# A selective-scan mixer over 8 chunks: its loop written out, three buffers in one closed ring, part of one token tile moved from GpSimd to VectorE, and the residual added on TensorE

## The diff under test

1. The loop over pairs of chunks, with register values in its waits, is written out: all chunks are generated with constants. The calls for a list of always-empty turned states and the extra semaphore increments (`wait_held`) go.
2. `h` and `db` go round one ring of three through all chunks.
3. In the slots of states 7 to 14, token tile 2 is left out of GpSimd's product and goes the way of tiles 0 and 1 instead: TensorE turns it into one of the two `hT` banks, which now alternate over three tiles, and VectorE adds it up in a third tile of `y`. At the end VectorE joins this tile with `acc[0]`.
4. The residual goes into the `out` bank as a product of the identity with `x_res`; the bank is copied straight to `x1`, in four pieces rather than two. GpSimd's add goes.
5. The transposes `duT` and their copies, whose result nothing read, go.
6. The input norm is made two chunks ahead, at the end of a chunk (slots 12 to 15), not one ahead at its start; chunks start from -2. The lists of work laid into the slots are ordered anew; `x1` is stored in slot 11, `bc` in slot 13, and the logits are stored from ScalarE's queue.

```diff
+        SPLIT = (7, 8, 9, 10, 11, 12, 13, 14)
+        def tiles_added(s):
+            return VT + 1 if s in SPLIT else VT
...
+        MID = [["uT0", "uT1"], [], ["yT0", "yT1", "yT2", "yT3"], ["out0"],
+               ["out1"], ["out2"], ["out3"], [],
+               ["dti0"], ["dti1"], ["dt0"], ["dt2"],
+               ["xhT0", "xhT1"], ["rt0", "z2"], ["z3"], ["xnT0", "xnT1"]]
+        END = [[], [], ["xi0"], ["xi1"],
+               ["xi2"], ["xi3"], ["z0"], ["bc"],
+               [], ["ct"], ["dt1"], ["dt3"],
+               ["z1"], ["rt1"], [], []]
...
-        def ring(par, s):
-            return (s if par == 1 else NS + s) % 3
-        def reach(par, s):
-            return 2 if par == 1 and s < 2 else 3
+        def ring(q, s):
+            return (q * NS + s) % 3
...
-                with eng.Fori(0, (CHUNKS - 2) // 2) as pair:
-                    chunk(pair * 2 + 1, 1, pair, (1, 1, 1))
-                    chunk(pair * 2 + 2, 0, pair, (1, 1, 1))
+                for q in range(-2, CHUNKS + 1):
+                    chunk(q)
... GpSimd
-                            if post and s == 7:
-                                pool.tensor_tensor(x1[:], xhat[:], x1[:], ALU.add).then_inc(x1_ready, 1)
...
-                        late = h[ring(par, s)][:, :, VT * P:]
+                        first = tiles_added(s)
+                        late = h[ring(q, s)][:, :, first * P:]
... TensorE
-                        for t in range(VT):
+                        for t in range(tiles_added(s)):
+                            n = added(q, s, t)
...
-                                pe.wait_ge(y_added, q * (NS * VT) + ((s - 1) * VT + t + 1))
+                                pe.wait_ge(y_added, n - 2)
                             for i in range(IB):
-                                last = pe.transpose(hT[t][:, i * P:(i + 1) * P], ...
+                                last = pe.transpose(hT[(n - 1) % 2][:, i * P:(i + 1) * P], ...
...
-                        for k in range(GT):
+                        for t in range(tiles_added(s), TT):
...
+                            pe.matmul(bank[:, 0:D], ident[:], x_res[:, k, :], start=True, stop=False)
+                            for j in range(IB):
+                                last = pe.matmul(bank[:, 0:D], du[nxt][:, j, k * P:(k + 1) * P],
+                                                 w_out_sb[:, j, :], start=False, stop=(j == IB - 1))
... VectorE
+                        def join(q):
+                            dve.wait_ge(sum_done, (q + 1) * NS)
+                            dve.wait_ge(y_added, added(q, SPLIT[-1], VT))
+                            dve.tensor_tensor(acc[0][:], acc[0][:], y[:, VT, :], ALU.add).then_inc(joined, 1)
...
+                                if i == 0 and len(adds) > VT:
+                                    add_state(*adds.pop(0))
+                                if i in (1, 3) and adds:
+                                    add_state(*adds.pop(0))
...
+                                if ahead and s == 12 and i == 0:
+                                    moments_in()
+                                if pre and 3 <= s < 7 and i < SPILL:
+                                    tap(s - 3, i)
```

More of the change, by code:

```diff
@@ L154, in mixer_moe @@
         GT = TT - VT
[L155 to L172, removed]
@@ new lines, in mixer_moe, with added_before, added @@
+        assert NS % NBB == 0 and NS % NCC == 0 and NS - 1 not in SPLIT
+        def tiles_added(s):
+            return VT + 1 if s in SPLIT else VT
+        def added_before(s):
+            return sum(tiles_added(k) for k in range(s))
+        NADDED = added_before(NS)
+        assert NADDED % 2 == 0
+        def added(q, s, t):
+            return q * NADDED + added_before(s) + t + 1
+        MID = [["uT0", "uT1"], [], ["yT0", "yT1", "yT2", "yT3"], ["out0"],
+               ["out1"], ["out2"], ["out3"], [],
+               ["dti0"], ["dti1"], ["dt0"], ["dt2"],
+               ["xhT0", "xhT1"], ["rt0", "z2"], ["z3"], ["xnT0", "xnT1"]]
@@ L191, in mixer_moe @@
         OF_POST = ("yT", "out", "xhT", "rt")
[L192 to L215, removed]
+        def flags_of(q):
+            return 0 <= q < CHUNKS, q >= 1, -1 <= q < CHUNKS - 1, q + 2 < CHUNKS
+        def wanted(names, q):
+            units, post, pre, ahead = flags_of(q)
+            return [n for n in names if (post if kind_of(n) in OF_POST else units if kind_of(n) == "uT" else
+                                         ahead if kind_of(n) == "xnT" else pre)]
@@ L217, in wait @@
+        USE = {}
+        in_bank = [0, 0]
+        for q in range(-2, CHUNKS + 1):
+            for name in wanted(ORDER, q):
+                USE[q, name] = len(USE), BANK[name], in_bank[BANK[name]]
+                in_bank[BANK[name]] += 1
         def wait(eng, semaphore, value):
-            if not isinstance(value, int) or value > 0:
+            if value > 0:
                 eng.wait_ge(semaphore, value)
[L222 to L246, removed]
@@ L266, in run @@
-                with eng.Fori(0, (CHUNKS - 2) // 2) as pair:
-                    chunk(pair * 2 + 1, 1, pair, (1, 1, 1))
-                    chunk(pair * 2 + 2, 0, pair, (1, 1, 1))
-                chunk(CHUNKS - 1, 1, CHUNKS // 2 - 1, (1, 1, 0))
-                chunk(CHUNKS, 0, CHUNKS // 2, (0, 1, 0))
-            return run
[L274 to L280, removed]
+                for q in range(-2, CHUNKS + 1):
+                    chunk(q)
@@ L319, in mixer_moe @@
             h = [sb1(f"h{k}", [P, IB, TC]) for k in range(3)]
-            da_side = [sb1(f"da_side{k}", [P, TC]) for k in range(2)]
             carry = sb1("carry", [P, 2, NS, IB])
-            y = sb1("y", [P, VT, DI])
+            y = sb1("y", [P, VT + 1, DI])
             x_res = sb1("x_res", [P, TT, D])
@@ L363, in _, with chunk @@
                         sp.dma_start(dst, src).then_inc(weights_loaded, 16)
-                    def chunk(q, par, pair, flags):
-                        units, post, pre = flags
-                        prev, following = neighbours(q, par, pair)
+                    def chunk(q):
+                        units, post, pre, ahead = flags_of(q)
+                        par = q % 2
                         a = q + 1
[L369 to L374, removed]
+                        p = q - 1
+                        if ahead and q + 2 > 0:
+                            sp.wait_ge(xn_ready, (q + 2) * TT)
+                            sp.dma_start(x_in[:], x_rows[row_of(q + 2)]).then_inc(x_loaded, 16)
                         if post:
                             sp.wait_ge(x1_stored, q * 16)
-                            sp.sem_inc(wait_held, 1)
-                            sp.dma_start(x_res[:], x_rows[prev]).then_inc(xres_loaded, 16)
+                            sp.dma_start(x_res[:], x_rows[row_of(p)]).then_inc(xres_loaded, 16)
                         if units:
                             sp.wait_ge(b_stored, (q + 1) * 16)
[L384 to L390, removed]
+                        for s in range(NS):
+                            if units:
+                                wait(sp, db_ready, q * NS + (s - NBB + 1))
+                                sp.dma_start(bb[s % NBB][:], b_scratch[par, s:s + 1, :].partition_broadcast(P)
+                                             ).then_inc(bb_loaded[s % NBB], 16)
                                 wait(sp, g_ready, q * NS + (s - NCC + 1))
@@ new lines, in chunk @@
+                            if pre and s == 13:
+                                evacuated(sp, q, "bc")
+                                for k in range(NBB):
+                                    wait(sp, bb_loaded[k], q * ((NS // NBB) * 16))
+                                for k in range(NCC):
+                                    wait(sp, cc_loaded[k], q * ((NS // NCC) * 16))
+                                sp.dma_start(b_scratch[1 - par], bc[:]).then_inc(b_stored, 16)
+                            if post and s == 15:
+                                sp.wait_ge(xhat_ready, q * TT)
+                                sp.dma_start(xhat_rows[row_of(p)], xhat[:]).then_inc(xhat_stored, 16)
@@ L465, in _, with chunk @@
                     pool.tensor_scalar(a_sb[:], a_exp[:], -1.0, None, ALU.mult).then_inc(a_ready, 1)
-                    def chunk(q, par, pair, flags):
-                        units, post, pre = flags
+                    def chunk(q):
+                        units, post, pre, ahead = flags_of(q)
+                        par = q % 2
+                        nxt = 1 - par
                         a = q + 1
                         p = q - 1
-                        nxt = 1 - par
+                        c = q + 2
@@ L500, in chunk @@
                                 newton(nt_mid, mv_mid, guess_mid, p * 2 + 2, norm_mid, p * 7 + 1)
+                            if ahead and s == 13:
+                                pool.wait_ge(aggr_in, c * TT + TT)
```

(72 more changed lines are left out.)

346 lines of the change are left out of this document (117 added, 229 removed).

## The computation

```python
x = inputs                                      # (2, 2048, 256)
n = (x - mean(x)) / sqrt(var(x) + 1e-5)         # input norm
xz = n @ W_in                                   # 256 -> 2 x 512
xi, z = split(xz, 2)
u = silu(causal_conv4(xi, conv_w) + conv_b)     # 512 channels
dt_in, Bm, Cm = split(u @ W_x, [256, 272])      # Bm, Cm: 16 states each
dt = softplus(dt_in @ W_dt + b_dt)
A = -exp(A_log)                                 # (512, 16)
# for each channel i and state s, along the tokens t:
#   h[t] = exp(dt[t] * A[i, s]) * h[t-1] + dt[t] * u[t] * Bm[t, s]
#   y[t] = sum over s of h[t] * Cm[t, s], + u[t]
x1 = x + (y * silu(z)) @ W_out                  # residual add
xhat = norm(x1); logits = rms_norm(xhat) @ router.T + bias
out = x1 + experts(xhat, logits)                # second half
```

## Baseline

| | before |
|---|---|
| median of 3 runs | 1509.97 us (1508.85 to 1511.77) |
| the profiled execution | 1507.22 us, span 1505.4 us |
| GpSimd busy, whole span | 1095.2 us (73%) |
| VectorE busy | 1140.0 us (76%) |
| TensorE busy | 1046.1 us (69%) |
| ScalarE busy | 820.4 us (54%) |
| scans, count x mean | 512 x 1269 ns |
| `db` products on GpSimd | 128 x 4530 ns |
| `h * C` products on GpSimd | 128 x 2357 ns |

### Profiler output for the unedited kernel

How to read it: one execution, slowest core, us unless ns; L and a number is a source line. 1 busy time by engine, 2 the same in 40 slices (tenths; PEclk the granted TensorE clock), 3 DMA queues, 4 the chain that set the end, 5 groups by cost and what they waited for, 6 DMA issues and landing times. The chain is left out here.

```text
span 1505.4 us, 19884 instructions
## 1 busy us (share of the span) xinstructions
PE 1046.1 (69%) x5771; PEld 772.1 (51%) x5771; DVE 1140.0 (76%) x1555; ACT 820.4 (54%) x1451; POOL 1095.2 (73%) x522
## 2 busy tenths in 40 slices
PE   4666758858765785776578588565641177999996
PEld 1244445436435544644544464464431166888885
DVE  2098869889986988987798898689806875767664
ACT  3366645846665584675558467556320005767774
POOL 1399998999999899999989999999910042333332
PEclk9878859979986996997689699676675589999999
DMA  2211211131131122113112211211223003555651
GB/s 89 58 49 53 72 52 46 50 103 62 44 111 43 53 74 79 53 53 102 53 42 74 90 51 55 87 53 53 68 70 133 0 0 108 182 185 163 198 151 22
DMA packets 84926, 116.19 MB, mean 77 GB/s; under 512 B 7674, under 2 KB 62180, under 8 KB 84708
## 3 DMA queue, kind: packets, MB, share of 16 engines
q1 hardware_dynamic: 78692, 106.71, 21.9%
q0 software_dynamic: 6144, 8.39, 3.0%
HBM read 101.68 MB, written 13.40 MB: 76 GB/s over the span
## 5 line engine op out<-in xcount | busy, mean ns | idle before, releaser
L965 DVE TENSOR_TENSOR_SCAN h<-dx,carry,db 128x512 f32<-128x512 f32 x512 | 634.1, 1269 | 163.4 <-POOL db L523 72.6
L523 POOL TENSOR_TENSOR db<-du,bb 128x2048 f32<-128x2048 f32 x128 | 579.8, 4530 | 4.4 <-DMA bb<-b_scratch 2.5
L679 ACT ACTIVATE dx<-dt,a_sb 128x512 f32<-128x512 f32 x512 | 347.8, 689 | 358.1 <-DVE h L965 343.1
L532 POOL TENSOR_TENSOR h<-h,cc 128x1024 f32<-128x1024 f32 x128 | 301.6, 2357 | 14.5 <-ACT carry L672 14.3
L798 PE MATMUL hT<-ident,h 128*128 128x128 f32 x1024 | 178.2, 327 | 178.0 <-DVE h L965 121.9
L798 PEld LDWEIGHTS hT<-ident,h 128*128 128x128 f32 x1024 | 144.8, 169 | 242.2 <-issue 112.9
L816 PE MATMUL acc<-ident,h 128*128 128x128 f32 x1024 | 162.8, 312 | 52.4 <-POOL h L532 52.4
L816 PEld LDWEIGHTS acc<-ident,h 128*128 128x128 f32 x1024 | 141.7, 164 | 85.4 <-POOL h L532 60.9
L924 DVE SCALAR_TENSOR_TENSOR y<-hT,c_tok,y 128x512 f32<-128x512 f32 x240 | 174.0, 727 | 11.3 <-PE hT L798 11.3
L1487 POOL DMA_INDIRECT out_dram<-ye,scatter_idx x32 | 51.0, 1594 | 151.2 <-DVE ye L1679 146.3
L899 PE MATMUL mm<-u,w_x_sb 128*128 128x512 f32 (+1 forms) x192 | 97.3, 655 | 11.4 <-ACT u L618 11.4
(11 more groups left out here) (205 smaller groups left out, 1838.3 us busy)
## 6 DMA issues: line engine op xcount, KB each, us to landing
bb<-b_scratch SPq DMA_DIRECT2D x128, 256.0 KB, 3.3
w<-in_L_ffn_fc_weight_dram SPq DMA_DIRECT2D x32, 1024.0 KB, 6.8
cc<-b_scratch SPq DMA_DIRECT2D x128, 128.0 KB, 2.9
x_in<-in_L_attn_inputs_dram SPq DMA_DIRECT2D x8, 512.0 KB, 3.5
x_res<-in_L_attn_inputs_dram SPq DMA_DIRECT2D x8, 512.0 KB, 5.3
out_dram<-x_res SPq DMA_DIRECT2D x8, 512.0 KB, 3.9
xhat_dram<-xhat SPq DMA_DIRECT2D x8, 512.0 KB, 4.6
b_all<-in_L_ffn_fc_bias_dram SPq DMA_DIRECT2D x1, 2048.0 KB, 14.6
```

The costliest lines, as they stand in the source:

```text
L523: pool.tensor_tensor(db[ring(par, s)][:], du[par][:], bb[k % NBB][:].unsqueeze(1).broadcast_to([P, IB, TC]), ALU.mult).then_inc(db_ready, 1)
L532: pool.tensor_tensor(late, late, cc[s % NCC][:].unsqueeze(1).broadcast_to([P, IB, GT * P]), ALU.mult).then_inc(g_ready, 1)
L679: act.activation(dst[:], dt[par][:, i, :], ACT.Exp, scale=a_sb[:, i, s:s + 1]).then_inc(da_ready, 1)
L965: dve.tensor_tensor_scan(h[ring(par, s)][:, i, :], decayed, added, carry[:, par, s, i:i + 1], ALU.mult, ALU.add).then_inc(scan_done, 1)
```

## Forecast, written ahead of the run

GpSimd was taken to set the mixer's pace, the bound then passing to VectorE. A chunk of about 126.5 us was to fall 5.5 us to about 121, 44 us over eight chunks, giving 1467 us (1445 to 1490).

## Timing with the edit

The edit hardly moved the run time (+0.31%).

| | before | after |
|---|---|---|
| median | 1509.47 us (13 runs, 1507.23 to 1513.48) | 1514.19 us (13 runs, 1509.73 to 1519.07) |
| ratio to before | | 1.0031, 95% interval 1.0018 to 1.0044 |
| span of the profiled execution | 1505.4 us | 1508.0 us |
| first scan starts | 76.1 us | 87.9 us |
| last scan starts | 1086.0 us | 1087.0 us |

The account below looks back on a forecast made before the run.

Parts of the forecast that it names:

- Start and end change by a few microseconds in either direction: Ahead of and behind the chunk loop: prologue and tail were to change by a few microseconds, longer or shorter.
- GpSimd's work falls by about 12 us a chunk, VectorE's rises by about 6: Mixer, each chunk: GpSimd's work from about 121 to 109 us, VectorE's from about 109 to 115 us.
- VectorE's work ends at 115 us, its waits at about 5, the chunk at 121: Mixer chunk: VectorE's 115 us of work, about 5 us waiting for decays; chunk about 121 us, 5.5 us less.
- So the bound passes to VectorE: Mixer loop: VectorE replaces GpSimd as the limit, so only part of GpSimd's 12 us a chunk comes back.
- The loop's own waits are gone: Loop over chunks: its own waits were to vanish, counted among the gains without a size of their own.
- The way to a slower kernel that the forecast named: Split slots: VectorE stalls about 2 us in each of 64 for hT banks, about 1530 us; slower overall given 0.05.

## Looking back

### Why the prediction was wrong

The forecast was 1467 us (1445 to 1490): GpSimd sets the pace, the change takes 12 us a chunk from it and gives VectorE 6.5 us, so that eight chunks (each of 16 slots, one for each state) get 5.5 us shorter each, with start and end moving by a few microseconds. The measured time is 1514.19 us against 1509.47, 0.3% slower.

**The main cause: two waits that the reordering made, outside the balance of the engines.** They cost 30 us, 2.0%. With both removed and all else as changed, the kernel took 1484.55 us, 0.9831 of the time before. One alone was separated: with only the load of the next input chunk moved from the head of a chunk's loads to slot 6, it took 1498.91 us. The other's price is the difference.

- *The load order, 15.7 us, give or take 3.* The input norm, now two chunks ahead, ends in slot 14. The load that waits for it stood first in SyncE's queue, ahead of the broadcast rows of B. The row for a chunk's first product was asked for 5.3 us ahead of the product in the changed kernel, and GpSimd waited for it in six chunks, 14.8 us in all; with the load moved it was asked for 22.5 us ahead, and GpSimd did not wait.
- *The bank map, 14.5 us, give or take 5.* Four projection products ahead of the loop were all given one PSUM bank; the table interleaves them with products in the other bank that exist only within the loop. Each then waited for the three taps on the one before, 6.7 us apart, where with alternating banks they came 2.2 to 3.1 us apart. TensorE idled 3.2 us ahead of each product, and its granted clock fell to 0.77 in the mean of that stretch, so that a product took 3.5 us and not 1.98. The first scan went from 76.1 to 87.9 us; with both repairs it started at 72.0 us. (The output products of the last chunk alternated too in that run, which took TensorE from 11.1 to 10.6 us.)

**"Start and end change by a few microseconds in either direction"** is the step that failed most. The start took 11.8 us longer, the end 1.6 us. The forecast went by the lists of the steady chunk and did not walk them through a chunk in which most of the work is absent. The late rows of B at the chunk boundaries it had nowhere in its sum.

**"GpSimd's work falls by about 12 us a chunk, VectorE's rises by about 6"** was right. GpSimd's product fell from 2358 to 1815 ns in the mean and its busy time in a full chunk from 123.5 to 112.4 us; VectorE's rose from 111.2 to 116.7 us. On the contention of the two engines: GpSimd's products of `du` and B took 4527 ns in the mean after and 4530 ns before, with 46 us more busy time on VectorE. The Trainium skill, GPSIMD Engine Reference, section 8 (Key points), says that the two share SBUF interfaces and contend when VectorE's instruction has two SBUF inputs or runs in a 2-port mode; VectorE's added adds read one operand from PSUM, and this trace agrees that they do not slow GpSimd.

**"VectorE's work ends at 115 us, its waits at about 5, the chunk at 121"** was mis-sized, above all in the waits. The work came to 116.7 us. The waits came to 11.3 us, and to 9.9 us with both new waits removed. The forecast counted those for ScalarE's decays alone; with both removed these were 4.1 us a chunk, and 2.5 us at the taps of the convolution (0.3 before the change), 1.7 us for `hT` and 1.3 us for `db` came on top. So a full chunk went from 129.4 to 126.6 us, 2.8 us less and not 5.5. In the traces the scans, first to last, took 17.5 us less than before (1009.9 to 992.4 us) where the forecast had 44. That is 26.5 us, less the 4.1 us by which the start was earlier than before; by the medians 17.6 us lie between 1484.55 us and the forecast. (The length of a chunk, 126.5 us, was a mean that includes the lighter first and last chunk, and 1510 less 44 is 1466 us, not 1467.)

**"So the bound passes to VectorE"** was half right. VectorE is the busiest engine, 116.7 of 128.0 us, yet a kernel in which its third adds and the join were cut to 8 columns, 4.7 us of its work a chunk, with every wait kept, took 1502.64 us, only 1.4 us less a chunk; its waits for ScalarE's decays rose from 21.1 to 34.7 us in 737 us. Part of this is a chain: laid-in product on TensorE, ScalarE's copy that waits for it, and behind the copy the next decays. With the copies put behind the decays slots 8 to 10 lost 1.8 us, and the kernel took 1508.54 us. The Trainium skill, PSUM — Partial Sum Buffer, section "Engine vs sequencer instructions", calls ScalarE's queue strict FIFO and says that matmuls start and complete in program order. By that rule a copy that waits holds the decays behind it, and the trace agrees: ScalarE stood idle 3.22 us ahead of such a copy, and the decays followed it at once. What fixes the other slots that did not move was not settled.

**The share itself**, a third token tile that VectorE adds up in eight of the 16 states so that GpSimd need not multiply it, brought nothing. With it alone taken back the kernel took 1507.08 us, 0.5% less than with it: slots 9 to 13 took 32.6 us and not 37.2, and the stall for GpSimd came back in slot 14, 12.04 us and not 6.80. GpSimd spent the relief idling, 15.6 us a chunk and not 5.9 before. The trace names what it waited for: 7.3 us a chunk for the scans whose `h` it multiplies, 4.3 us for VectorE's taps of the convolution (0.8 before).

**"The loop's own waits are gone"** gave nothing: the loop written out alone, on the kernel before, took 1508.48 us, ratio 0.9995 (0.9985 to 1.0004). What the scans did gain, 10.8 us from first to last, sits where a chunk ends and the next begins: slots 15 and 0 took 16.5 us and not 23.2, and the slots between took 111.5 us and not 106.2. By the trace of the kernel before, the larger part of the boundary's gain comes from the closed ring of three buffers, and the scans' waits for `acc`, 38.5 us in the whole trace before, are gone, as forecast: its boundaries took 27.0 us where the ring started afresh and 18.7 us where it did not, 8.3 us at every second boundary, or 4.2 us a chunk. No run changed the ring alone, and what the earlier norm gave was not tried apart.

**The way to a slower kernel that the forecast named**, stalls of 2 us in each split slot for the `hT` banks, was not what happened: VectorE's waits for `hT` were 8.9 us in 737 us. (Its sum was off too: 64 stalls of 2 us are 128 us, which gives about 1594 us and not 1530.) The kernel is slower at the start, and most of what it gained at the boundaries it lost in the slots between.

### What to carry to other kernels

When a schedule is held in tables, walk them through the first and last rounds, where most entries are absent: a fixed bank that alternates in the full round can fall on one bank there. When work is moved later, look at every queue in which something waits for it, and at what stands behind that wait: a load that is not urgent must not be ahead of one that is. Count the work of a round from one full round and not from a mean over all, count every wait of the engine that is to become the bound and not the largest alone, and test a bound by making the work smaller with all waits kept, before a share of work is moved on its account.

### What the runs showed of the hardware beyond what I expected

Taking 4.7 us of VectorE's 116.7 us a chunk away brought 1.4 us, although VectorE was at 91% of the full chunk. An engine so busy can still follow another's chain, as its idle time moves with its work.

The idle time that the profile puts down to "issue" at VectorE was not removed by writing the loop out: 11.6 us in two waits with the loop, 40.7 us in eight without it, at the same kernel time. The 11.6 us, and 38.2 of the 40.7 us, stand ahead of the first two slots of odd chunks, where the ring of buffers starts afresh. In the other odd chunks of the kernel before the same waits, as long, are put down to the sums in `acc`. By place and length, then, "issue" was here a wait whose releaser the profile did not find.

A chain of single waits cost TensorE twice. With 3.2 us of idling ahead of each of its products at the start, its granted clock was 0.77 in the mean from 20 to 45 us, and four matmuls of 128x512 took 3.49 us; before the change, at 1.00, they took 1.98 us.

Moving one 512 KB load from the boundary (589.08 us in chunk 4) to slot 6, in six chunks, was worth 15.7 us by the medians and 10.0 us between the two profiled executions, while the waits that the profile names after it come to 14.8 us.
